# Writing bfloat16 expert weights back to DRAM in the first token half, and moving the V projection behind layer norm

## What was changed

Two parts. In the expert stage two internal DRAM tensors hold bfloat16 copies of the weights. In the first token half (`ch2 == 0`) each tile is streamed and cast as before and then written to its copy by a DMA on SyncE's queue that waits for the cast. In the second half it is loaded from the copy straight into its slot. In the V projection the groups of matmuls that stood between layer norm steps move behind all of layer norm.

```diff
+    d_cw1 = nc.dram_tensor("cw1", [E, NFT, 128, 1024], BF16, kind="Internal").ap()
+    d_cw2 = nc.dram_tensor("cw2", [E, ND, 128, 4096], BF16, kind="Internal").ap()
...
-        if tt == 1:
-            v_stream(0)
-        if tt >= 2:
-            v_fill(0, tt - 2)
...
-    v_fill(0, NT - 2)
-    v_fill(0, NT - 1)
-    v_stream(1)
-    for tt in range(NT):
-        v_fill(1, tt)
+    for nh in range(2):
+        wdep = [] if nh == 0 else [v_last_mm]
+        wtoks = [stream(wdep, wvbf[:, k * 1024:(k + 1) * 1024],
+                        d_wv[nh][:, k * 1024:(k + 1) * 1024]) for k in range(4)]
+        wt = tmax(*wtoks)
+        for tt in range(NT):
...
-    def w2_stream(ch2, e2, dt2):
+    wb_state = {"w1": [None] * 4, "w2": [None, None]}
+
+    def wb_dma(deps, dst, src, sem):
+        return b.emit("sync", deps, lambda e, o=dst, i=src: e.dma_start(o, i),
+                      inc=sem, k=16)
+
+    def w1_load(ch2, e2, ft):
+        slot = ft % 4
+        if ch2 == 0:
+            tok = stream(tmax(w1_free[slot], wb_state["w1"][slot]),
+                         w1bf[slot][:, :], d_w1[e2, ft])
+            wb_state["w1"][slot] = wb_dma([tok], d_cw1[e2, ft],
+                                          w1bf[slot][:, :], f"sWC1_{slot}")
+            return tok
+        return dma_in(tmax(w1_free[slot], wb_state["w1"][slot]),
+                      w1bf[slot][:, :], d_cw1[e2, ft], sem=f"sWC1_{slot}")
+
+    def w2_load(ch2, e2, dt2):
         slot = dt2 % 2
...
+        if ch2 == 0:
+            toks = [stream(tmax(w2_free[slot], wb_state["w2"][slot]),
+                           w2bf[slot][:, k * 1024:(k + 1) * 1024],
+                           d_w2[e2, dt2][:, k * 1024:(k + 1) * 1024])
+                    for k in range(4)]
+            wb_state["w2"][slot] = wb_dma(tmax(*toks), d_cw2[e2, dt2],
+                                          w2bf[slot][:, :], f"sWC2_{slot}")
+            return toks
+        return [dma_in(tmax(w2_free[slot], wb_state["w2"][slot]),
+                       w2bf[slot][:, :], d_cw2[e2, dt2], sem=f"sWC2_{slot}")]
...
-                wtok = stream([w1_free[slot]], w1bf[slot][:, :], d_w1[e_, ft])
+                wtok = w1_load(ch, e_, ft)
```

More of the change, by code:

```diff
@@ L285, in build_program @@
     xnT_r = xnT[:, :].rearrange("p (d t) -> p d t", d=ND)
[L287 to L310, removed]
     for tt in range(NT):
@@ L348, in build_program @@
         pread(page, 0, ln_tok[tt])
-        if tt == 1:
-            v_stream(0)
-        if tt >= 2:
-            v_fill(0, tt - 2)
     ln_all = ln_tok[NT - 1]
-    v_fill(0, NT - 2)
-    v_fill(0, NT - 1)
-    v_stream(1)
-    for tt in range(NT):
-        v_fill(1, tt)
-    v_ready = tmax(*vst["evacs"])
+    v_last_mm = None
+    v_evacs = []
+    for nh in range(2):
[4 more added lines that the diff above has]
+        for tt in range(NT):
+            page, hh = 2, tt % 2
+            deps = tmax(ln_tok[tt], wt, pdeps(page, hh))
+            tk = None
+            for dt in range(ND):
+                tk = mm(deps if dt == 0 else [],
+                        half(page, hh),
+                        xnT_r[:, dt, tt * 128:(tt + 1) * 128],
+                        wvbf[:, dt * 512:(dt + 1) * 512],
+                        start=(dt == 0), stop=(dt == ND - 1), inc=(dt == ND - 1))
+            v_last_mm = tk
+            dst = v_ap[:, tt, nh * 8:(nh + 1) * 8, 0:64]
+            src = half(page, hh).rearrange("p (h c) -> p h c", h=8)
+            ev = act(tmax(tk, t_vones), dst, src, AF.Identity)
+            pread(page, hh, ev)
+            v_evacs.append(ev)
+    v_ready = tmax(*v_evacs)
     comb_tok = [None] * NT
@@ L648, in cb_emit @@
         return tmax(*toks)
-    def w2_stream(ch2, e2, dt2):
-        slot = dt2 % 2
[L652 to L655, removed]
+    wb_state = {"w1": [None] * 4, "w2": [None, None]}
[13 more added lines that the diff above has]
+    def w2_load(ch2, e2, dt2):
+        slot = dt2 % 2
+        if ch2 == 0:
[8 more added lines that the diff above has]
+                       w2bf[slot][:, :], d_cw2[e2, dt2], sem=f"sWC2_{slot}")]
     fin_state = {"xfree": [None, None, None], "ofree": [None, None]}
@@ L721, in build_program @@
             if ft == 28:
-                pend_w2[(ch, e_, 0)] = w2_stream(ch, e_, 0)
+                pend_w2[(ch, e_, 0)] = w2_load(ch, e_, 0)
             elif ft == 30:
-                pend_w2[(ch, e_, 1)] = w2_stream(ch, e_, 1)
+                pend_w2[(ch, e_, 1)] = w2_load(ch, e_, 1)
         for dt in range(ND):
@@ L729, in build_program @@
             if wtoks is None:
-                wtoks = w2_stream(ch, e_, dt)
+                wtoks = w2_load(ch, e_, dt)
             wt = tmax(*wtoks)
@@ L757, in build_program @@
             if dt + 2 <= ND - 1:
-                pend_w2[(ch, e_, dt + 2)] = w2_stream(ch, e_, dt + 2)
+                pend_w2[(ch, e_, dt + 2)] = w2_load(ch, e_, dt + 2)
             if nxt is not None and 4 <= dt < 8:
                 ftp = dt - 4
-                pend_w1[(nxt[0], nxt[1], ftp)] = stream(
-                    [w1_free[ftp % 4]], w1bf[ftp % 4][:, :], d_w1[nxt[1], ftp])
+                pend_w1[(nxt[0], nxt[1], ftp)] = w1_load(nxt[0], nxt[1], ftp)
             if nxt is not None and dt == 2:
```

## The program it belongs to

```python
xn = layernorm(x)                                   # x: (8, 2048, 1024) float32
# attention: 16 heads of 64
qkv = xn @ qkv_w.T + qkv_b
out = softmax(q @ k.T / sqrt(64)) @ v
attn = out @ proj_w.T + proj_b
# experts: 8 of them, top 2 weigh in, all 8 are computed for every token
comb = sum(onehot(topk(xn @ gate_w + gate_b, 2)) * softmax(topk_vals))
h = gelu(einsum('btd,edf->ebtf', xn, w1) + b1)      # w1: (8, 1024, 4096)
y = einsum('ebtf,efd->ebtd', h, w2) + b2            # w2: (8, 4096, 1024)
result = x + attn + einsum('ebtd,bte->btd', y, comb)
```

## The kernel as it stood

| what | value |
|---|---|
| time, median of 2 runs | 6779.14 us (6486.02 and 7072.27) |
| profiled execution, its time | 6452.76 us |
| profiled execution, span of the slowest core | 6451.2 us |
| TensorE (PE) matmul busy | 5300.6 us, 82% |
| VectorE (DVE) busy | 1870.8 us, 29% |
| ScalarE (ACT) busy | 1499.6 us, 23% |
| DRAM read, written by one core | 570.69 MB, 8.39 MB |
| chain that ended last, by engine | PE 68%, DMA 13%, DVE 8%, issue 7%, ACT 3% |
| chain, largest lines | PE L216 67%, DMA stg<-w 11% |

### Profiler output for the unedited kernel

The page is one execution under the profiler, slowest core; times in us unless marked ns, Lnnn a source line. Parts: engine busy times, 40 slices in busy tenths (PEclk is TensorE's granted clock), DMA queues, the critical chain, the costliest instruction groups (busy, mean ns, idle before and its releaser), DMA issues.

```text
span 6451.2 us, 68753 instructions; the slowest of 8 cores (6435.3 to 6451.2 us)
## 1 busy us (share of the span) xinstructions
PE 5300.6 (82%) x24976; PEld 2341.1 (36%) x24976; DVE 1870.8 (29%) x3355; ACT 1499.6 (23%) x2678; POOL 8.8 (0%) x20
## 2 busy tenths in 40 slices
PE   3566767666676768999999999998999999999997
PEld 1223323232232323444444444443444444444443
DVE  2243351533415231222222222223222222222222
ACT  3222414223142333221121121120220220220220
POOL 0000000000000000000000000000000000000000
PEclk7756566565655658999999999999999999999998
DMA  2000000000000002443443444444443444444444
GB/s 67 23 1 7 1 7 7 1 7 1 7 4 4 4 1 66 143 153 125 142 155 128 144 147 134 143 141 160 141 150 130 138 150 128 141 149 131 144 149 145
DMA packets 162586, 583.55 MB, mean 90 GB/s; under 512 B 18754, under 2 KB 18882, under 8 KB 162258
## 3 DMA queue, kind: packets, MB, share of 16 engines
q1 hardware_dynamic: 159954, 570.76, 27.3%
q0 software_dynamic: 2304, 8.39, 0.3%
HBM read 570.69 MB, written 8.39 MB: 90 GB/s over the span
## 4 chain that ended last, share of the span: by engine, by line
PE 68%; DMA 13%; DVE 8%; issue 7%; ACT 3%; DVEq 0%; SPq 0%; ACTq 0%; POOL 0%; POOLq 0%
PE pg L216 67%; DMA stg<-w 11%; DVE mqparts L478 3%; ACT attnT L229 2%; DVE w2bf L209 1%; DVE aot L558 1%; DVE mqbf L490 1%; DVE cols L487 1%; DVE cols L555 1%; DVE w1bf L209 1%; DMA y<-fout 1%; PE pg L496 1%; DVEq L89 0%; PE pg L222 0%; DMA stg<-wqk 0%
## 5 line engine op out<-in xcount | busy, mean ns | idle before, releaser
L216 PE MATMUL pg<-xnT,w1bf 128*128 128x512 bf16 x8192 | 1845.1, 389 | 181.6 <-DVE w1bf L209 178.4
L216 PE MATMUL pg<-h_sb,w2bf 128*128 128x512 bf16 x8192 | 1784.1, 380 | 35.9 <-DVE ysc L749 35.7
L229 ACT ACTIVATE h_sb<-pg,b1r_sb 128x512 bf16<-128x512 f32 x1024 | 703.4, 687 | 2421.6 <-PE pg L216 2421.6
L216 PEld LDWEIGHTS pg<-xnT,w1bf 128*128 128x128 bf16 x8192 | 815.8, 100 | 1208.2 <-issue 289.6
L216 PEld LDWEIGHTS pg<-h_sb,w2bf 128*128 128x128 bf16 x8192 | 800.0, 98 | 1016.4 <-issue 64.0
L209 DVE CAST w1bf<-stg 128x1024 bf16<-128x1024 f32 x512 | 355.2, 694 | 1369.9 <-DMA stg<-w 1369.8
L478 DVE TENSOR_REDUCE mqparts<-pg 128x1 f32<-128x1024 f32 x512 | 591.2, 1218 | 365.0 <-PE pg L216 365.0
L209 DVE CAST w2bf<-stg 128x1024 bf16<-128x1024 f32 x512 | 355.4, 694 | 1017.7 <-DMA stg<-w 1017.6
L229 ACT ACTIVATE attnT<-pg 128x512 bf16<-128x512 f32 x1024 | 505.6, 781 | 322.0 <-PE pg L216 321.9
L216 PE MATMUL pg<-qh,kh 65*128 65x512 bf16 x1024 | 458.8, 619 | 0.6
L216 PE MATMUL pg<-kh,qh 64*128 64x512 bf16 x1024 | 446.1, 612 | 7.4 <-ACT kh L229 7.4
(11 more groups left out here) (66 smaller groups left out, 933.3 us busy)
## 6 DMA issues: line engine op xcount, KB each, us to landing
stg<-w SPq DMA_DIRECT2D x1024, 512.0 KB, 4.1
xring<-x SPq DMA_DIRECT2D x16, 512.0 KB, 3.8
stg<-wqk SPq DMA_DIRECT2D x32, 256.0 KB, 2.7
fxr<-x SPq DMA_DIRECT2D x16, 512.0 KB, 5.6
y<-fout POOLq DMA_DIRECT2D x16, 512.0 KB, 4.9
stg<-wv SPq DMA_DIRECT2D x8, 512.0 KB, 5.6
stg<-proj SPq DMA_DIRECT2D x8, 512.0 KB, 4.2
b1r_sb<-b1r SPq DMA_DIRECT2D x1, 128.0 KB
```

The source lines that it names most:

```text
L216: e.matmul(o, l, r, start=s, stop=t),
L229: e.activation(o, i, f, bias=bi, scale=sc, accum_out=a),
```

## Timing with the edit

The kernel became slower by 5.5%.

The account below looks back on a forecast made before the run. TensorE was taken to set the end in the expert stage. From 6486 us: plus 480 (first half), minus 124 (second half), minus 15 (V projection), about 6820 us, between 6620 and 7020, with a 0.86 chance of slower.

Parts of the forecast that it names:

- The mechanism: Expert stage, first token half: write-backs on SyncE's in-order queue wait for casts, so only one load is in flight.
- two wrong terms: First token half, per expert: w1 tiles at 5.5 us against 3.6, 53 us; second matrix's loads bring it near 60.
- The cost of the first half: Expert stage, first token half: loads held behind write-backs cost near 60 us an expert, 480 us for eight.
- One w1 tile in 5.5 us: First half: landing, cast, hand-overs and part of a write, against 3.6 us of matmuls; 53 us over 28 tiles.
- About 7 us an expert for the second matrix: First half: the second matrix's loads also end on a write-back, raising 53 us to near 60 an expert.
- Slow matmuls after waits: Second half: slow matmuls behind the w1 cast waits go, some 35 us saved; no such term for the first half.
- The second half: Expert stage, second token half: bfloat16 loaded straight into tiles, half the bytes and no cast, saves 124 us.
- Both terms: Second half's savings: 89 us of w1 cast waits and some 35 us of slow matmuls behind them.
- The V projection: At the start: layer norm without V groups between gains 45 us, the 16 moved groups cost about 30; gain 15.
- The other side: First half: lone load well below 4.1 us, write hides, tile 3.9 us, loss only 100 us; kernel about 6450 us.

## Looking back

### Why the prediction was right

It forecast 6820 us, within 6620 to 7020; the median is 6843.16, the ratio 1.0551. The mechanism was right. That the figure came so close is partly luck: inside the cost of the first half two wrong terms cancel, and that cost (by 59 us) and the saving of the second half (by 18) were both forecast too small, which cancels in part.

**The main cause.** SyncE issues its DMAs in the order of its list, and each write-back stands in that list behind the cast that it copies, ahead of the next weight load. So the next load waits for the cast as well, and the two staging buffers no longer work in turn. SyncE's waits for w1 casts in the first token half went from 89.0 to 1188.0 us, and that half from 1925 to 2464 us (core 4). With every write-back kept but issued two loads later, those waits were 85.6 us and the half took 2037 us. With the order kept and the write cut to one partition of each tile, the kernel still took 6787.42 us, 319 us over the kernel before.

On this the Trainium skill has a sentence, in "DMA: Bandwidth & Descriptors", section "Anatomy of one DMA — SWDGE (gpsimd) path": a semaphore wait happens on the sequencer that issues, before dispatch, and the DMA engines themselves do not wait. The trace agrees for SyncE's queue: its waits grew by 1099 us while the median landing of a load went only from 4.0 to 4.1 us in that half.

**The cost of the first half, forecast 480 us, measured 539.** Its parts were off both ways.

- *One w1 tile in 5.5 us, against 3.6 for its matmuls.* Too much. From 2898.12 to 2922.40 us five tiles took 4.86 us each on core 0. The 5.5 held 4.1 us for the landing, 0.69 for the cast, 0.3 for hand-overs and part of a 256 KB write. The 4.1 was a median over all loads; while tiles of w1 are loaded one at a time, a load landed in 3.6 us, and in 3.4 us with the write cut to one partition, so the write added little. The hand-overs were longer: 0.48 us alone lie between the issue of a write-back and that of the next load. The 123 shorter waits of the matmuls for w1 come to 200 us, with 31 us put down to `h_sb` at the same place 29 an expert, where I had 53.
- *About 7 us an expert for the second matrix.* Far too little, 29 were measured. Tiles 29 and 31 of w1 (counted from 0) stand in SyncE's list behind four 512 KB loads of w2 and their write-back. These two waits an expert were the 89.1 us of before, 5.6 us each; they became 16 waits of 14.6 to 18.7 us, 258 us in all, 169 more. The waits for ysc add 65 us: on VectorE it stands behind the cast of the next expert's w1 tile, and the load of that tile behind a write-back of w2.
- *Slow matmuls after waits.* Left out for this half, though the prediction counted their absence in the other; measured 65 us by the records, some 74 with the matmuls that are missing from the trace.

**The second half, forecast 124 us saved, measured 142.** Both terms hold. I had 89 us for the waits for w1 casts, which were 89.6 us and are gone; with the waits for ysc (15.1) and for the output tile fout (4.8) they were 110 us and shrink to 2.7. I had 35 us for slow matmuls: without its waits the half falls from 1809.5 to 1774.3 us, as the granted clock goes from 0.97 to 1.00. Half the bytes and no cast are a real gain; it is merely smaller than the price of the first half.

**The V projection, forecast 15 us, measured 14.** I had 45 us less for layer norm and 30 us more behind it. On core 4 its last transposes start 44.9 us earlier (110.77 us instead of 155.63), and the moved half of V takes 30.19 us; before and after:

```profile
155.63 1.01 PE L222 MATMUL pg<-ident_sb,xntok 128*128 128x128 bf16 x8 [4.31 <-DVE xntok L336]
...
110.77 1.01 PE L224 MATMUL pg<-ident_sb,xntok 128*128 128x128 bf16 x8 [4.73 <-DVE xntok L312]
117.71 30.19 PE L218 MATMUL pg<-wvbf,xnT 128*128 128x512 bf16 x125 [5.93 <-DVE wvbf L211]
```

This part alone was not run; the start of the experts in both traces shows it.

**The other side, 6450 us.** It asked for a lone load that lands well below 4.1 us and a write that hides, so that a tile costs 3.9 us. Both came about in part: the load of a w1 tile landed in 3.6 us, and the write added about 0.2 (3.4 without its bytes). The tile cost 4.86 us all the same, because load, cast, the issue of the write-back and the issue of the next load stand one behind the other: in one round 3.44 us from the issue of the load to the cast, 0.77 from there to the issue of the write-back, and 0.48 to the issue of the next load.

### What to carry to other kernels

Before a DMA that waits for a computation is put into a queue, see what stands behind it: prefetches that were independent now wait with it. A store belongs behind the loads that should already be under way, two `stream` calls further down here (6428 and 6434 us instead of 6843), or, which was not tried, in a list that nothing urgent shares. Price the change by what it does to the loads in flight (two became one), then look for the place where several loads stand in a row ahead of an urgent one: there the loss was largest for each wait, about 16 us instead of 5.6. Follow the delay into the next list as well: a cast that waits for its load holds back what stands behind it on VectorE. And take the landing time of a load from the stretch where it matters, not from a median over different stretches (3.6 us here, where the median of all was 4.1).

### What the runs showed that I had not expected

**A held-back list multiplies the worst wait.** The two waits behind the w2 loads grew from about 5.6 to 16 us each, and TensorE came out of them at half clock in the stretches shown here. In the timeline of TensorE of the changed kernel (core 4, first expert):

```profile
2659.02 3.61 PE L218 MATMUL pg<-xnT,w1bf 128*128 128x512 bf16 x15 [1.35 <-DVE w1bf L211]
2678.67 9.19 PE L218 MATMUL pg<-xnT,w1bf 128*128 128x512 bf16 x32 [16.04 <-DVE w1bf L211]
2702.78 5.41 PE L218 MATMUL pg<-xnT,w1bf 128*128 128x512 bf16 x15 [14.92 <-DVE w1bf L211]
```

and in stretches around the first long wait (the clock is the last but two):

```profile
2658.00:2662.00 4.00, 2.97 (x13) 1.40 (x15) 0.69 (x1) 1.14 (x2) 0.00 (x0) 1.00 0.55 134
2663.00:2678.00 15.00, 0.00 (x0) 0.00 (x0) 3.05 (x5) 0.41 (x1) 0.00 (x0) 0.60 0.59 205
2679.00:2683.00 4.00, 4.00 (x11) 1.43 (x10) 0.26 (x1) 0.66 (x1) 0.00 (x0) 0.50 0.55 197
2683.00:2687.00 4.00, 4.00 (x20) 1.80 (x19) 0.43 (x1) 1.40 (x3) 0.00 (x0) 1.00 0.63 150
```

Around a wait of 1.35 us between tiles the clock was 1.00 (2.4 GHz); after 16.04 us without a matmul it was 0.50 (1.2 GHz) for the next 4 us, and then full again. The Trainium skill, "TensorE: Matmul & The Clock Gate", section "HAM oscillation — how this bites in real kernels", describes batches of matmuls that each start at half rate after a wait for DMA; the trace agrees for the long waits. Some shorter ones were followed by slow matmuls too: after 2.59 us, 16 matmuls took 5.30 us instead of 3.61, with a mean clock of 0.63 in the first 3 us.

**Writes beside loads were not free, but not visible one by one either.** While the changed kernel loads tiles of w1 (2560 to 2620 us), one load and one 256 KB write are under way: the load landed in 3.6 us, the write in 2.2, where a load took 3.2 us in the kernel before. With the write-backs issued two loads later, the loads of the same stretch landed in 4.0 us and the writes in 4.3 (core 4):

```profile
stg<-w SPq DMA_DIRECT2D x18, 512.0 KB, 4.0
cw<-w1bf SPq DMA_DIRECT2D x18, 256.0 KB, 4.3
```

Over that whole half it is 4.7 us for the loads and 4.6 for the 256 KB writes.

**The V stage can run at a lower clock on some cores.** In the second execution of the changed kernel V's two halves took 35.27 and 35.93 us on core 0, at a granted clock of 0.85 and 0.76, and 30.19 and 29.83 us on core 4. On core 0 the move of V gained nothing (experts from 2550.3 us, 2547.1 before), and with the write-backs issued later the experts start there at 2545.1 us (2535.5 on core 4). What sets this apart was not tried.
